# The first solve of a delta-rule scan divided between VectorE and GpSimd, and three chunk loads moved behind a square root

## The edit

ScalarE issues the loads of chunks 5, 6 and 7 after the second pair of roots (rows 8 to 15 of the moments) and no longer before them. VectorE's first solve covers blocks 0 to 3 of the first window, with temporaries of its own (M2, V2, M3, V3) and a semaphore of its own, `first_done`. GpSimd solves blocks 4 to 15 of it, with the code that it uses for later windows, between its first pair products and its first `sqp`. VectorE waits for GpSimd's part at block 4.

```diff
-            for r in range(PAIRS_OF_B + 1, BT):
-                load_chunk(r)
             roots(1, B, 2 * B)
+            for r in range(PAIRS_OF_B + 1, BT):
+                load_chunk(r)
...
+        EARLY = 4
+        M2, V2 = sb("M2", [P, EARLY, HD, 2]), sb("V2", [P, EARLY, HD, 2])
+        M3, V3 = sb("M3", [P, EARLY, HD, 1]), sb("V3", [P, EARLY, HD, 1])
...
-            def solve(w, s, k):
+            def solve(w, s, k, lo=0):
...                                            # each operand is cut to blocks lo to NB
+                XS, Y2, Y3, Z2, Z3 = X[:, s, lo:NB], N2[:, lo:NB], N3[:, lo:NB], T2[:, lo:NB], T3[:, lo:NB]
...
             for k in range(2 * MB - 1):
                 pairs(0, 0, k)
+            for k in range(3 * MB):
+                solve(0, 0, k, EARLY)
             window(0, 0)
...                                            # VectorE, first_solve: blocks 0 to EARLY
+                X0, N2, N3, T2, T3 = X[:, 0, 0:EARLY], M2, M3, V2, V3
...
-                v.tensor_tensor(by, late(1), g(1), ALU.mult).then_inc(solved, 1)
+                v.tensor_tensor(by, late(1), g(1), ALU.mult).then_inc(first_done, 1)
...
                         v.wait_ge(step[h], at)
-                        if b == 0 and h == 0:
+                        if first and b == 0:
+                            v.wait_ge(first_done, 13)
+                        if b == (EARLY if first else 0) and h == 0:
                             v.wait_ge(x_ready, w + (MB + 1))
```

More of the change, by code:

```diff
@@ L207, in _ @@
                 load_chunk(g + 1)
+            roots(1, B, 2 * B)
             for r in range(PAIRS_OF_B + 1, BT):
                 load_chunk(r)
-            roots(1, B, 2 * B)
             act.wait_ge(chain, SECOND)
@@ L379, in scan @@
          beta_ready, v_ready, uc_ready, oT_ready, back_ready, xw_in, xh_ready, tp_ready, nT_ready, pj_set, pj_ready,
-         staged, passed, consts) = map(sem, (
+         staged, passed, consts, first_done) = map(sem, (
                        "step0 step1 outer0 outer1 S_ready Sc_ready u_ready sqp_ready o_in_ready o_ready ow_ready "
@@ L383, in scan @@
                        "beta_ready v_ready uc_ready oT_ready back_ready xw_in xh_ready tp_ready nT_ready pj_set pj_ready "
-                       "staged passed consts").split())
+                       "staged passed consts first_done").split())
         step = [step0, step1]
@@ L798, in pairs @@
                     last.then_inc(pairs_ready, 1)
-            def solve(w, s, k):
+            def solve(w, s, k, lo=0):
                 def g(lag):
                     at = first_pair(lag, False)
[L804 to L809, removed]
+                    return G[:, lo:NB, at:at + MB - lag].rearrange("p n (o c) -> p n o c", o=1) \
+                        .broadcast_to([P, NB - lo, HD, MB - lag])
+                XS, Y2, Y3, Z2, Z3 = X[:, s, lo:NB], N2[:, lo:NB], N3[:, lo:NB], T2[:, lo:NB], T3[:, lo:NB]
+                late = lambda lag: beta[:, s, lo:NB, :, lag:MB]
+                early = lambda lag: beta[:, s, lo:NB, :, 0:MB - lag]
+                x = lambda a, b: XS[:, :, :, a * MB + b:a * MB + b + 1]
                 if k == 0:
@@ L812, in solve @@
                     pool.wait_ge(beta_ready, w + 2)
-                    pool.tensor_tensor(lag_of(X[:, s], 1), late(1), g(1), ALU.mult).then_inc(solved, 1)
+                    pool.tensor_tensor(lag_of(XS, 1), late(1), g(1), ALU.mult).then_inc(solved, 1)
                 if k == 1:
                     pool.wait_ge(solved, w * SV + 2)
-                    pool.tensor_tensor(N2[:], late(2), g(2), ALU.mult).then_inc(solved, 1)
+                    pool.tensor_tensor(Y2, late(2), g(2), ALU.mult).then_inc(solved, 1)
                 if k == 2:
                     pool.wait_ge(solved, w * SV + 3)
-                    pool.tensor_tensor(N3[:], late(3), g(3), ALU.mult).then_inc(solved, 1)
+                    pool.tensor_tensor(Y3, late(3), g(3), ALU.mult).then_inc(solved, 1)
                 if k == 3:
                     pool.wait_ge(solved, w * SV + 4)
-                    pool.tensor_tensor(T2[:], lag_of(X[:, s], 1)[..., 1:3], lag_of(X[:, s], 1)[..., 0:2], ALU.mult
+                    pool.tensor_tensor(Z2, lag_of(XS, 1)[..., 1:3], lag_of(XS, 1)[..., 0:2], ALU.mult
                                     ).then_inc(solved, 1)
@@ L825, in solve @@
                     pool.wait_ge(solved, w * SV + 5)
-                    pool.tensor_tensor(lag_of(X[:, s], 2), N2[:], T2[:], ALU.add).then_inc(solved, 1)
+                    pool.tensor_tensor(lag_of(XS, 2), Y2, Z2, ALU.add).then_inc(solved, 1)
                 if k == 5:
                     pool.wait_ge(solved, w * SV + 6)
-                    pool.tensor_tensor(T3[:], N2[:, :, :, 1:2], x(1, 0), ALU.mult).then_inc(solved, 1)
+                    pool.tensor_tensor(Z3, Y2[:, :, :, 1:2], x(1, 0), ALU.mult).then_inc(solved, 1)
                 if k == 6:
                     pool.wait_ge(solved, w * SV + 7)
-                    pool.tensor_tensor(N3[:], N3[:], T3[:], ALU.add).then_inc(solved, 1)
+                    pool.tensor_tensor(Y3, Y3, Z3, ALU.add).then_inc(solved, 1)
                 if k == 7:
                     pool.wait_ge(solved, w * SV + 8)
-                    pool.tensor_tensor(T3[:], x(3, 2), x(2, 0), ALU.mult).then_inc(solved, 1)
+                    pool.tensor_tensor(Z3, x(3, 2), x(2, 0), ALU.mult).then_inc(solved, 1)
                 if k == 8:
                     pool.wait_ge(solved, w * SV + 9)
-                    pool.tensor_tensor(x(3, 0), N3[:], T3[:], ALU.add).then_inc(solved, 1)
+                    pool.tensor_tensor(x(3, 0), Y3, Z3, ALU.add).then_inc(solved, 1)
                 for lag in range(1, MB):
@@ L842, in solve @@
                         pool.wait_ge(solved, w * SV + (9 + lag))
-                        pool.tensor_tensor(lag_of(X[:, s], lag), lag_of(X[:, s], lag), early(lag), ALU.mult
+                        pool.tensor_tensor(lag_of(XS, lag), lag_of(XS, lag), early(lag), ALU.mult
                                         ).then_inc(x_ready if lag == MB - 1 else solved, 1)
@@ L922, in g @@
                     at = first_pair(lag, False)
[L923 to L929, removed]
+                    return G[:, 0:EARLY, at:at + MB - lag].rearrange("p n (o c) -> p n o c", o=1) \
+                        .broadcast_to([P, EARLY, HD, MB - lag])
@@ L930, in first_solve @@
+                X0, N2, N3, T2, T3 = X[:, 0, 0:EARLY], M2, M3, V2, V3
+                late = lambda lag: beta[:, 0, 0:EARLY, :, lag:MB]
+                early = lambda lag: beta[:, 0, 0:EARLY, :, 0:MB - lag]
+                x = lambda a, b: X0[:, :, :, a * MB + b:a * MB + b + 1]
+                by = lag_of(X0, 1)
                 v.wait_ge(G_ready, 3)
                 v.wait_ge(beta_ready, 2)
-                v.tensor_tensor(by, late(1), g(1), ALU.mult).then_inc(solved, 1)
-                v.tensor_tensor(N2[:], late(2), g(2), ALU.mult).then_inc(solved, 1)
@@ L934, in first_solve @@
[L934 to L946, removed]
+                v.tensor_tensor(by, late(1), g(1), ALU.mult).then_inc(first_done, 1)
+                v.tensor_tensor(N2[:], late(2), g(2), ALU.mult).then_inc(first_done, 1)
+                v.tensor_tensor(N3[:], late(3), g(3), ALU.mult).then_inc(first_done, 1)
@@ new lines, in first_solve @@
+                v.wait_ge(first_done, 4)
+                v.tensor_tensor(T2[:], by[..., 1:3], by[..., 0:2], ALU.mult).then_inc(first_done, 1)
+                v.wait_ge(first_done, 5)
+                v.tensor_tensor(lag_of(X0, 2), N2[:], T2[:], ALU.add).then_inc(first_done, 1)
+                v.tensor_tensor(T3[:], N2[:, :, :, 1:2], x(1, 0), ALU.mult).then_inc(first_done, 1)
+                v.wait_ge(first_done, 7)
+                v.tensor_tensor(N3[:], N3[:], T3[:], ALU.add).then_inc(first_done, 1)
@@ L947, in first_solve @@
+                v.wait_ge(first_done, 8)
+                v.tensor_tensor(T3[:], x(3, 2), x(2, 0), ALU.mult).then_inc(first_done, 1)
+                v.wait_ge(first_done, 9)
+                v.tensor_tensor(x(3, 0), N3[:], T3[:], ALU.add).then_inc(first_done, 1)
+                v.wait_ge(first_done, 10)
                 for lag in range(1, MB):
-                    v.tensor_tensor(lag_of(X[:, 0], lag), lag_of(X[:, 0], lag), early(lag), ALU.mult
-                                    ).then_inc(x_ready if lag == MB - 1 else solved, 1)
+                    v.tensor_tensor(lag_of(X0, lag), lag_of(X0, lag), early(lag), ALU.mult
+                                    ).then_inc(first_done, 1)
```

## The computation

```python
h = x + attn(layernorm(x)); out = h + ffn(layernorm(h))
# attn: layernorm again, one projection to q, k, v, beta; 16 heads of 16, k normalised
retrieval = einsum('bhij,bhj->bhi', S, k_t)
S = S + einsum('bhi,bhj->bhij', beta_t * (v_t - retrieval), k_t)
o_t = einsum('bhij,bhj->bhi', S, q_t)          # 1024 steps in a row
# then o @ w_out + b_out
# ffn: 64 experts, softmax router, top 8 of 64, capacity 128, plus a shared expert
```

## Baseline

| what | value |
| --- | --- |
| median of 3 runs | 2271.07 us (2269.92 to 2274.01) |
| profiled execution, and its span | 2268.18 us, 2266.5 us |
| busy over the span: PE, VectorE (DVE), ScalarE (ACT), GpSimd (POOL) | 1825.7, 1700.7, 850.6, 1309.1 us |
| 20 to 40 us: DVE busy, PE busy, share of the DMA engines | 11.08, 13.06 us, 1.06 |
| 40 to 60 us: DVE busy, PE busy, share of the DMA engines | 19.83, 16.57 us, 0.85 |
| 80 to 100 us: DVE, POOL busy | 10.46, 12.28 us |
| 100 to 120 us: DVE, POOL busy | 18.56, 6.86 us |
| 120 to 140 us: DVE, POOL busy | 19.55, 14.01 us |

### One profiled run, no edit

One profiled execution on the slowest core, in us unless ns is written; L12 is line 12 of the kernel. 1 busy time (PEld: TensorE's weight loads), 2 busy tenths in 40 slices (PEclk: granted clock), 3 DMA queues, 4 the chain that ended last, 5 costly groups with the idle time before them and its releaser, 6 DMA issues. The chain is left out here.

```text
span 2266.5 us, 39629 instructions
## 1 busy us (share of the span) xinstructions
PE 1825.7 (81%) x11264; PEld 1442.3 (64%) x11264; DVE 1700.7 (75%) x4155; ACT 850.6 (38%) x2348; POOL 1309.1 (58%) x1013
## 2 busy tenths in 40 slices
PE   6488988988989889888888887764688886777775
PEld 3376776767767767677677676654555553666564
DVE  6699999889988988989989999983544454545542
ACT  2245444444444544544544433225133331222221
POOL 0277877868868768678777787747000000455554
PEclk9699999999999999999999999997889998888988
DMA  8212212122122122121311220007352223577773
GB/s 231 94 29 84 66 38 85 30 67 79 34 77 75 38 67 56 57 66 31 94 57 38 66 66 10 10 8 228 94 139 79 75 79 84 146 170 175 182 171 73
DMA packets 280790, 189.69 MB, mean 84 GB/s; under 512 B 177696, under 2 KB 272032, under 8 KB 278560
## 3 DMA queue, kind: packets, MB, share of 16 engines
q1 hardware_dynamic: 261040, 161.28, 24.6%
q0 software_dynamic: 12288, 18.88, 4.9%
q10 hardware_dynamic: 7280, 7.34, 1.0%
HBM read 116.92 MB, written 70.55 MB: 83 GB/s over the span
## 5 line engine op out<-in xcount | busy, mean ns | idle before, releaser
L647 PE MATMUL sc_S<-sc_outer,ident 128*128 128x128 f32 x4096 | 592.3, 292 | 208.4 <-DVE sc_outer L1001 172.5
L647 PEld LDWEIGHTS sc_S<-sc_outer,ident 128*128 128x128 f32 x4096 | 510.7, 197 | 354.3 <-issue 181.3
L870 POOL TENSOR_TENSOR sc_sqp<-sc_Sc,sc_lanes 128x1024 f32<-128x1024 f32 x256 | 519.4, 2029 | 140.2 <-ACT sc_Sc L556 137.1
L979 DVE TENSOR_REDUCE sc_DU<-sc_prod 128x32 f32<-128x544 f32 x512 | 370.5, 724 | 40.8 <-DVE sc_prod L967 37.1
L967 DVE TENSOR_TENSOR sc_prod<-sc_S,sc_lanes 128x512 f32<-128x512 f32 x512 | 351.0, 686 | 53.1 <-PE sc_S L647 31.6
L1001 DVE TENSOR_TENSOR sc_outer<-sc_DU,sc_lanes 128x512 f32<-128x512 f32 x512 | 352.8, 689 | 17.1
L556 ACT COPY sc_Sc<-sc_S 128x128 f32<-128x128 f32 x512 | 191.8, 387 | 388.9 <-DVE sc_prod L967 388.6
L852 POOL TENSOR_TENSOR sc_uq<-sc_U,sc_KQ 128x256 f32<-128x256 f32 x256 | 196.8, 769 | 174.7 <-ACT sc_U L505 174.7
L654 PE MATMUL sc_OT<-ident,sc_sqp 128*128 128x128 f32 x2048 | 272.4, 277 | 0.0
L654 PEld LDWEIGHTS sc_OT<-ident,sc_sqp 128*128 128x128 f32 x2048 | 239.9, 145 | 0.0
L701 PE MATMUL sc_pj<-pj_W,pj_nT 128*128 128x512 f32 x448 | 236.6, 610 | 0.7 <-ACT sc_pj L526 0.7
(11 more groups left out here) (187 smaller groups left out, 2826.4 us busy)
## 6 DMA issues: line engine op xcount, KB each, us to landing
sc_lanes<-lanes_dram SPq DMA_DIRECT2D x16, 2048.0 KB, 8.0
lanes_dram<-sc_stage SPq DMA_DIRECT2D x112, 256.0 KB, 4.1
wgu<-in_L_ffn_w_gate_dram SPq DMA_DIRECT2D x64, 192.0 KB, 3.1
wgu<-in_L_ffn_w_up_dram SPq DMA_DIRECT2D x64, 192.0 KB, 3.6
wd<-in_L_ffn_w_down_dram SPq DMA_DIRECT2D x64, 192.0 KB, 3.7
rows_dram<-rt_rows SPq DMA_DIRECT2D x16, 640.0 KB, 3.3
scan_dram<-sc_ow SPq DMA_DIRECT2D x16, 512.0 KB, 4.2
x_again<-in_L_attn_x_dram SPq DMA_DIRECT2D x8, 1024.0 KB, 12.1
```

The lines of the kernel that those rows point to most:

```text
L647: last = pe.matmul(S[h][:, 0:HI * HD].rearrange("p (i j) -> p i j", j=HD), m["ident"][:], outer[:, h, :, t, :], start=False, stop=t == MB ...
L870: pool.tensor_tensor(sqp[:, g, :, r].rearrange("p j (t i) -> p j t i", i=HD), Sc[:, b % RS].rearrange("p j (o i) -> p j o i", o=1) .broadc ...
L979: v.tensor_reduce(diff[b % 2][:, h], prod[:, b % 2, half[h]], AX.X, ALU.add, negate=True).then_inc(step[h], 1)
```

## Measured

About level: a run takes 0.26% less time than it did.

The changed kernel takes 2265.73 us (median of 10 runs, 2259.39 to 2269.03), against 2270.88 us before (10 runs, 2269.67 to 2276.43). The ratio is 0.9974, with a 95% interval of 0.9963 to 0.9985: about 6 us faster by the ratio (3.4 to 8.4 us by its interval), 5.2 us by the medians, where the prediction had 2258 us, 13 us faster. The profiled execution took 2264.68 us, with a span of 2263.0 us.

A forecast was written before the change was run, and what follows sets the result against it. The prediction took VectorE's chain to set the end, idle or at work nobody needs yet. From 2271 us it took 5 us (front) and 8 us (scan), giving 2258 us; range 2252 to 2265 us, 0.93 for faster.

The forecast's parts named there:

- 5 us in the front: Front: second roots run earlier, removing 6 us of VectorE's idle time, less 1 us for later loads; gain 5 us.
- 8 us in the scan: Start of the scan: VectorE solves 4 blocks instead of 16, 4 us against 11.85 us; block 0 goes on 8 us earlier.
- beside a busy GpSimd I take 4 us: VectorE's quarter of the first solve: twelve operations at no less than 0.29 us make 3.5 us, taken as 4 us.
- the square roots could run 6 us earlier: Front, ScalarE: second roots placed before the last loads can run at about 26.3 us instead of 32.30 us.
- without a gap: Front behind the roots: VectorE and TensorE work continuously (VectorE 19.83 of 20 us), so the rest moves up.
- 1 us off for the loads: Front: DMA engines full from 20 to 40 us, chunks 5 to 7 issued later but needed 6 us earlier; costs 1 us.
- GpSimd's lateness: Scan: GpSimd's own products start some 12 us late but catch up before block 4, so the 8 us stay.
- 9 to 15 us of the estimate: GpSimd's twelve-block solve: 3840 elements at 2.3 to 4.0 ns, ending between 100 and 106 us, before VectorE's block 4.
- ScalarE's copies: Scan, block 4: where ScalarE would first wait for GpSimd's late products, which catch up before then.

## Review

### Why the prediction missed

It forecast the direction rightly, faster, but 13 us of gain where the medians show 5.2 us: 5 us in the front, where the trace shows 2.33 us, and 8 us in the scan, where it shows about 3 us up to the first use of the solved `X`.

**The main cause is that VectorE's small solve does not run beside GpSimd's; it waits for it, operation by operation.** The prediction sized VectorE's quarter of the solve, twelve operations on blocks 0 to 3, at 4 us from its element count and the 0.29 us of a small operation. It took 8.99 us. With GpSimd's part held back until VectorE was done, and nothing else changed, the same twelve operations took 3.72 us, and 3.73 us in a second kernel with that edit. So 5.3 of the 8.99 us are time in which VectorE waited for GpSimd. The long operations end 0.08 to 0.26 us behind the end of a GpSimd operation, whatever their own length: one of 64 elements took 1.11 us beside GpSimd and 0.23 us alone. The step that failed was "beside a busy GpSimd I take 4 us": it added a surcharge of half a microsecond to 3.5 us, while the cost is a wait of up to one GpSimd operation each time.

The front's missing 2.7 us and the 5.0 us by which the solve stands above its 4 us make 7.7 us, next to the 7.8 us that the prediction had too much. That the two agree so closely is in part luck: the measured gain is known only to 3.4 to 8.4 us, and the lead of the traces is 5.5 us at the first use of `X` and 3.6 us late in the scan.

The profile before had a sign of it. This is VectorE's second operation of its full solve in the timeline of the kernel before:

```profile
92.41 2.47 DVE L933 TENSOR_TENSOR sc_N<-sc_beta,sc_G 128x512 f32<-128x512 f32 x1
```

It took 2.47 us, where one of the same size 3 us later took 1.10 us, and it ended at 94.88 us, 0.54 us behind GpSimd's output product (`sqp`) of block 0, which ran from 91.56 to 94.34 us. There it happened once, since GpSimd had nothing else to do; the change put twelve GpSimd operations beside twelve of VectorE. In the blocks of the scan the same two engines run side by side without this: in the kernel that held GpSimd back, GpSimd worked almost without a break from 91.92 to 110 us, and each of VectorE's retrievals in that time took 0.68 to 0.69 us. There one of VectorE's two inputs is in PSUM (`S`, `DU`), in the solve both are in SBUF. That this is what decides fits all these rows, but no run here moved an operand to test it.

The Trainium skill states this rule in "SBUF — State Buffer", section "SBUF: two separate sides": a VectorE operation with two SBUF inputs and a GpSimd operation that reads SBUF take a shared pair of ports in turn, whole instructions at a time, and the later one is blocked rather than slowed. The trace of this case agrees for the long operations: 1.11 us beside GpSimd and 0.23 us alone for one operation.

**The front gained 2.33 us and not 5.** That the square roots could run 6 us earlier was right (26.49 us against 32.63 for VectorE's first operation behind them). The step that failed was that VectorE works "without a gap" behind them, with 1 us off for the loads. VectorE's statistics of chunk 2 of x wait on one semaphore for chunks 2, 3 and 4 together, and ScalarE issues chunk 4 at 25.26 us:

```profile
25.26 0.37 ACTq L190 DMA_DIRECT2D fr_xs<-in_L_attn_x_dram  x1
```

The three were there only at 32.93 us, after 3.68 us of idle time. Before, the late roots hid that wait. With a semaphore for each chunk the idle time went and the scan began 4.13 us earlier than in the change, so the DMA was not the limit. The 1 us taken off for the later issue of chunks 5 to 7 was not needed either, as no later chunk was waited for. With the moved loads as the only edit, the first use of `X` came 2.29 us earlier than in the kernel before, and its time, 2266.68 us, cannot be told from no change.

**GpSimd's lateness was harmless in the change, as forecast, but the prediction overlooked one reader of its work.** GpSimd's twelve blocks took 13.6 us (88.41 to 102.03 us), within the 9 to 15 us of the estimate, and block 4 did not wait for them. The prediction looked only at block 4 and at ScalarE's copies. TensorE needs GpSimd's output products of blocks 0 and 1 in block 2 already, ahead of the update of block 3. In the change they were done at 106.75 us and TensorE came to them only at 112.84 us. With GpSimd held back until VectorE's part was done, they were done at 109.80 us, TensorE waited for them for 3.52 us, from 106.34 us on, and VectorE then waited 3.35 us for TensorE at block 4. An estimate from these times: a VectorE part of about 4 us, with GpSimd's products as early as in the change, would have met a wait of half a microsecond or less there, so this oversight alone would have cost the forecast little.

What stays open: at the start of GpSimd's first pair product of window 0 the change leads the kernel before by 5.2 us, at that of window 14 by 3.6 us, in the profiled executions. The kernel with both edits, a semaphore for each chunk and GpSimd held back, loses 3.2 us over the same stretch. For the change the last 1.2 us of it go between windows 13 and 14 (a start at 1289.26 us, against 1294.04 us before); no run here isolates it. The runs of one kernel spread by 10 us and more (2251.37 to 2264.78 us with both edits), so their medians do not show differences of 3 us; those are taken from the traces, one for each kernel.

### What to carry to other kernels

Before work is divided between VectorE and GpSimd, look at where VectorE's operands lie and at rows in which the two already overlap: if a VectorE operation ends just behind a GpSimd one and takes longer than others of its size, as the one of 2.47 us did here, count on it to cost up to the length of the GpSimd operation beside it. When an idle time is taken away, ask what the next wait of that engine is and when it is met, by issue plus landing time and by how many transfers share its semaphore; a wait that the old one hid sets the new limit. And follow each consumer of the engine that becomes late, TensorE's order included, not only the one that the change names.

### What was not expected of the hardware

VectorE can get in where GpSimd goes from one operation to its next. In the change two operations of 64 elements, the third and the sixth of VectorE's twelve, stood with no wait of their own behind an operation that GpSimd had held up. They started at 90.02 and 92.07 us, just as GpSimd's next began (90.03 and 92.06 us), and took only 0.25 and 0.23 us. VectorE's second operation was queued with no wait behind the first too, but GpSimd's first operation came in between, and it took 1.39 us. What decides which engine gets in, no run here shows. GpSimd paid little for the overlap: its twelve operations took 13.6 us beside VectorE's solve (88.41 to 102.03 us) and 13.2 us behind it (91.92 to 105.08 us). So the sharing was one-sided here, and the engine with the shorter operations paid.
